# Order of work in a mixture of experts: gates, down projection and output rows ahead of most of the next compaction, scatters ahead of gathers

**Profiler page.** How to read it: one execution, slowest core, us unless ns; L and a number is a source line. 1 busy time by engine, 2 the same in 40 slices (tenths; PEclk the granted TensorE clock), 3 DMA queues, 4 the chain that set the end, 5 groups by cost and what they waited for, 6 DMA issues and landing times. The chain is left out here.

```text
span 2913.2 us, 69931 instructions
## 1 busy us (share of the span) xinstructions
PE 2350.7 (81%) x24628; PEld 1733.1 (59%) x24628; DVE 1902.1 (65%) x4462; ACT 1545.0 (53%) x4232; POOL 1188.5 (41%) x1252
## 2 busy tenths in 40 slices
PE   3999698999759999999699968999875182896265
PEld 1777485777547777777477747677575051554243
DVE  5787537876455555555678744778545972797782
ACT  3888536887336666666588843888543010322111
POOL 2777206776012333332477711777400064110046
PEclk9999899999889999999899979999986586898577
DMA  2111101111101111111211110111003023001012
GB/s 78 35 35 32 52 1 31 35 34 28 45 12 35 35 35 34 32 34 31 59 32 35 32 44 6 33 35 35 20 0 114 0 36 52 2 2 41 18 25 34
DMA packets 77548, 95.47 MB, mean 33 GB/s; under 512 B 13360, under 2 KB 47280, under 8 KB 76464
## 3 DMA queue, kind: packets, MB, share of 16 engines
q1 hardware_dynamic: 65968, 82.91, 11.3%
q0 software_dynamic: 11264, 8.40, 2.2%
HBM read 27.57 MB, written 12.58 MB: 14 GB/s over the span
## 5 line engine op out<-in xcount | busy, mean ns | idle before, releaser
L635 POOL TENSOR_TENSOR t<-t 128x256 f32<-128x256 f32 x256 | 180.5, 727 | 416.4 <-DVE t L546 416.4
L950 POOL TENSOR_TENSOR qk<-t 128x512 f32<-128x512 f32 x128 | 162.1, 1287 | 401.8 <-issue 347.5
L649 POOL TENSOR_TENSOR t<-qn,comb 128x512 f32<-128x512 f32 x256 | 321.8, 1279 | 0.0
L503 ACT ACTIVATE prob<-psS,negmax 128x128 f32<-128x128 f32 x1024 | 278.6, 391 | 0.1
L555 DVE COPY kRs<-psS 128x512 f32<-128x512 f32 x128 | 88.6, 692 | 211.5 <-PE psS L361 211.5
L1748 POOL DMA_INDIRECT xg<-yd,idx x64 | 63.4, 990 | 324.9 <-DVE idx L1884 307.2
L546 DVE TENSOR_TENSOR t<-psF,comb 128x512 f32<-128x512 f32 x256 | 174.0, 680 | 20.2 <-PE psF L338 13.6
L635 POOL TENSOR_TENSOR qk<-t 128x256 f32<-128x256 f32 x256 | 183.1, 738 | 0.0
L510 ACT COPY probT<-psPO 128x512 f32<-128x512 f32 x256 | 148.7, 582 | 63.4 <-PE psPO L390 62.3
L563 DVE TENSOR_REDUCE ss<-sq 128x8 f32<-128x512 f32 x256 | 172.9, 675 | 9.5 <-ACT sq L463 9.5
L1028 POOL COPY ybuf<-H 128x256 f32 (+1 forms) x64 | 25.4, 400 | 370.9 <-PE psPO L1040 188.5
(11 more groups left out here) (300 smaller groups left out, 6593.5 us busy)
## 6 DMA issues: line engine op xcount, KB each, us to landing
VA<-V SPq DMA_DIRECT2D x384, 130.0 KB, 2.4
comb<-in_rope_a SPq DMA_DIRECT2D x4, 1024.0 KB, 6.4
yd<-Z SPq DMA_DIRECT2D x2, 2048.0 KB, 9.0
WA<-in_wqkv SPq DMA_DIRECT2D x4, 768.0 KB, 4.4
E<-in_ew SPq DMA_DIRECT2D x2, 1024.0 KB, 7.3
acc<-X SPq DMA_DIRECT2D x1, 2048.0 KB, 15.9
out_x<-X SPq DMA_DIRECT2D x1, 2048.0 KB, 17.1
W<-in_w SPq DMA_DIRECT2D x4, 384.0 KB, 6.5
```

The lines of the kernel that those rows point to most:

```text
L503: last = nc.scalar.activation(prob[:, q, s, :], psS[:, q, s * P:(s + 1) * P], ACT.Exp, bias=negmax[:, q, s:s + 1])
L635: return nc.gpsimd.tensor_tensor(out[:, a, :, 32 * h:32 * h + 32], x[:, a, :, 32 * h:32 * h + 32], y[:, a, :, 32 - 32 * h:64 - 32 * h], AL ...
L649: last = nc.gpsimd.tensor_tensor(out[:, 1], qn[:, 1], comb[:, u % TPB, x, 1].unsqueeze(1) .to_broadcast([P, HG, HD]), ALU.mult)
L950: last = nc.gpsimd.tensor_tensor(qk2[:, u % 2, :, :, 32 * h:32 * h + 32], t1[:, :, :, 32 * h:32 * h + 32], t2[:, :, :, 32 - 32 * h:64 - 32 ...
```

**Starting point.**

| What | Value |
|---|---|
| Time, median of 3 runs | 2910.06 us (2908.26 to 2917.85) |
| Profiled execution: its time, its span | 2915.01 us, 2913.2 us |
| PE, DVE, ACT, POOL busy, whole span | 81%, 65%, 53%, 41% |
| Gathers (L1748), both mixtures | 64 instructions, 63.4 us busy |
| Scatters (L1758), per mixture | 32 instructions, 1.55 us each at the median |
| Experts of the second mixture | about 2782 to 2910 us of the span |

**Computes.**

```python
def _L1_ffn_ref(x, Wg, W1, W2, W3):
    scores = (x_flat @ Wg.T).T
    top_vals, token_idx = jax.lax.top_k(scores, capacity)       # capacity 512, 8 experts
    token_w = jax.nn.softmax(top_vals, axis=-1)
    xg = x_flat[token_idx]
    h = silu(einsum('eic,ehc->eih', xg, W1)) * einsum('eic,ehc->eih', xg, W3)
    y = einsum('eih,ech->eic', h, W2) * token_w[..., None]
    out = zeros_like(x_flat).at[token_idx.reshape(-1)].add(y.reshape(-1, c))
...
x = x + 0.5 * _L1_ffn_ref(_layernorm(x), ...)
x = x + _L1_attn_ref(_layernorm(x), ...)
x = x + 0.5 * _L1_ffn_ref(_layernorm(x), ...)
```

**Modification.** In each turn, TensorE's `down` comes ahead of three of the four compaction groups instead of ahead of one. VectorE does both gated products after the first group of marks and the output rows of the same expert after the second; the output rows came one turn later before, and one turn of its loop falls away. GpSimd issues each scatter ahead of the gather that is two experts on, where the gather came first before. No instruction is added or removed.

```diff
                     for e in range(EX):
+                        scatter(e)
                         if e + LEAD < EX:
                             gather(e + LEAD)
-                        scatter(e)
...
                         if 1 <= n <= EX:
                             total(n - 1)
+                        if e >= 0:
+                            down(e)
                         if n < EX:
                             compact(n, 1)
                             compact(n, 2)
-                        if e >= 0:
-                            down(e)
-                        if n < EX:
                             compact(n, 3)
...
-                    for e in range(-LEAD, EX + 1):
+                    for e in range(-LEAD, EX):
                         n = e + LEAD
                         if n < EX:
                             ranks(n)
-                        if e >= 1:
-                            out_rows(e - 1)
                         if 1 <= n <= EX:
                             rows(n - 1)
                         if n < EX:
                             marks(n, 0)
+                        if e >= 0:
+                            gated(e, 0)
+                            gated(e, 1)
+                        if n < EX:
                             marks(n, 1)
-                        if 0 <= e < EX:
-                            gated(e, 0)
+                        if e >= 0:
+                            out_rows(e)
                         if n < EX:
                             marks(n, 2)
-                        if 0 <= e < EX:
-                            gated(e, 1)
                         if 1 <= n <= EX:
                             weights(n - 1)
                         if n < EX:
                             marks(n, 3)
```

**After the run.** New time over old: 1.0100, so slower.

| | Before | Changed |
|---|---|---|
| Time, median of 6 runs | 2911.0 us (2908.26 to 2917.85) | 2941.1 us (2933.27 to 2946.04) |
| Ratio, 95% interval | | 1.0100 (1.0081 to 1.0119) |
| Profiled execution: time, span | 2915.01, 2913.2 us | 2933.27, 2931.5 us |
| First mixture, start of gather 0 to start of last scatter | 114.5 us | 129.2 us |
| Second mixture, the same | 114.1 us | 129.7 us |

The change costs 30 us. The two mixtures hold all of it: 14.7 and 15.7 us in the profile. The two spans differ by 18 us only, because in the changed kernel's profiled execution, the fastest of its six, the first gather started at 2319.6 us instead of 2331.9 us, after work that the change doesn't touch.

The account below looks back on a forecast made before the run. GpSimd's instruction stream was taken to bound both mixtures before, a serial TensorE and VectorE turn of 14.0 us after; 5 us lost in each mixture, 10 us in all, gave 2920 us, between 2906 and 2938.

Parts of the forecast that it names:

- The bound before: Both mixtures: GpSimd's instruction stream bounds them, 12.9 us for a turn of four gathers and four scatters, almost without gap.
- The first scatter of a mixture comes some 6 us earlier: GpSimd, second mixture: scatter 0 gains about 6 us, mostly only by exchanging places with gather 2.
- The turn becomes a serial chain above GpSimd's: TensorE and VectorE in each turn: 12.56 us of steps plus 1.2 us estimated, 13.8 us, over GpSimd's 12.9 us.
- The clock adds 0.2 us to a turn: TensorE's turn: 0.2 us added for its lower level, from a mean granted clock of 0.87, making turns of 14.0 us.
- The end of the mixture: Second mixture: scatter 6 waits for rows until 2892.7 us; scatter 7 starts near 2903.6 us, before near 2898.6 us.
- The sum: Both mixtures: 5 us lost in each, 10 us in all, predicted time 2920 us.
- The strongest other way: Both mixtures: serial turn under 12.7 us, GpSimd stays the bound, gather 7 fills one wait; each gains 2.5 us: 2905 us.

**Why the direction was right and the size was not.**

The main cause: in the changed kernel VectorE weights an expert's output rows, which need TensorE's down matmuls, ahead of the last two groups of marks (the one-hot tiles) for a later expert, which don't. VectorE runs in order, so the marks wait for the down matmuls, and TensorE's next turn waits for the marks. A turn, the step from one expert to the next, became one serial path of 15.8 us, above the 12.9 us that GpSimd's DMA issues need. Moving the output rows behind the last marks, and nothing else, took the kernel with the engines' new order and GpSimd's old one from 2947.3 us to 2918.9 us (1.0133 to 1.0015 of the kernel before), and its turn from 15.15 to 12.86 us.

- **The bound before: right.** GpSimd issued without a gap, 12.9 us a turn.
- **The first scatter of a mixture comes some 6 us earlier: right.** It starts 19.05 us after the first gather instead of 24.67 us, 5.6 us earlier. The prediction was also right that this doesn't pay: the five turns behind it lose 14.6 us.
- **The turn becomes a serial chain above GpSimd's: right, and the steps named were those of the chain.** It was put at 13.8 us at the full clock. With four extra 512-column matmuls in TensorE's wait the granted clock stayed at 1.00 and a turn took 15.51 us, with three 14.86 us; less the 2.13 and 1.48 us by which they made that wait longer, both give 13.4 us.
- **The clock adds 0.2 us to a turn: wrong, and this is the step that failed.** It adds 2.4 us. Read off in the changed kernel, the up matmuls take 5.4 to 6.8 us from first to last, 6.1 us in the mean of five turns, where they take 3.7 us at the full clock, because the granted clock falls to the lower level just ahead of them in each turn. The turn says the same: 15.8 us less the 13.4 us above. Of the 2.9 us by which a turn grew, 0.5 us is the serial order at the full clock and 2.4 us the clock. The 0.2 us was set beside the mean clock of 0.87 over the old stretch, with no row that prices it. In the changed kernel TensorE is fed mark by mark for 5 us before the up matmuls, 61% busy and with no wait above 0.7 us, and then they start at half speed; that the fall comes from this feeding is not shown.
- **The end of the mixture: half right.** The forecast was that the last two scatters, 6 and 7 of 0 to 7, wait for their rows. Scatter 6 did, 16.3 us after scatter 5 where 14.0 us were forecast, for the same reason. Scatter 7 waited only 2.43 us for the landing of scatter 6, as before, since its rows were there.
- **The sum.** In the second mixture five turns cost 9.1 us more than forecast, scatter 6 another 2.3 us, scatter 0 another 0.5 us, and scatter 7 gave back 1.2 us: 10.7 us, which with the 5 us forecast makes the 15.7 us lost there.
- **The strongest other way,** that the engines' turn stays under GpSimd's, GpSimd remains the bound and some time is gained, did not come about. With the output rows moved last and GpSimd's old order GpSimd was the bound again, but even there the time was 1.0015 of before, not less.

The trace of the kernel before already held the price of the lower level. In two of its five turns the up matmuls took 5.4 us from first to last, as in these rows of the first and the last of them:

```profile
2843.25 2.08 PE L1804 MATMUL psS<-xgT,E 128*128 128x512 f32 x2 [0.67 <-ACT xgT L1849]
...
2847.59 1.02 PE L1805 MATMUL psF<-xgT,E 128*128 128x512 f32 x2
```

There it cost nothing, since GpSimd set the pace; in a serial turn every part of it counts.

GpSimd's new order, each scatter ahead of the gather two experts on, was no gain in itself: put alone into the kernel before it gave 2915.5 us, 1.0017 (1.0001 to 1.0033). Beside the engines' new order it made no clear difference either: 1.0100 with it and 1.0133 without, with intervals that overlap. It places a gather behind a scatter that may wait, so late rows delay the next gather, and a late gather delays rows two experts on. With the output rows last it left the time at 2925.5 us (1.0053) where the old order gave 2918.9 us (1.0015).

That VectorE's order alone makes the marks wait is plain in the changed kernel's timeline:

```profile
2858.57 0.69 DVE L1904 TENSOR_TENSOR ysb<-psPO,wsl 128x512 f32<-128x512 f32 x1 [0.84 <-PE psPO L1813]
2859.17 1.50 DVE L1877 TENSOR_SCALAR over<-iotab,pos 128x128 bf16<-128x128 bf16 x8
```

VectorE sits idle for 0.84 us until the down matmuls end, and the marks, which need none of them, start behind the output rows. In the kernel before, a group of marks started at 2815.92 us, beside down matmuls that started at 2815.87 us. The Trainium skill, "PSUM — Partial Sum Buffer", section "Engine vs sequencer instructions", says that VectorE's queue is strict first in, first out; these rows agree.

On the clock, the Trainium skill, "TensorE: Matmul & The Clock Gate", section "A second HAM failure mode: psum-queue depth-cycling", tells of a kernel in which short, frequent waits between groups of matmuls make the clock swing between its levels. The changed kernel agrees, with 1.00, 0.51 and 1.00 in one turn and no wait of TensorE above 0.7 us. The run with 20 extra 128-column matmuls in TensorE's wait goes beyond it: there the clock fell to 0.50 with TensorE busy 1.80 of 1.80 us before. Why it falls there stays open.

**What to carry to other kernels.**

On an engine that runs in order, ask of each instruction moved forward what it waits for, and whether anything behind it feeds the next turn; an early consumer of the slowest producer turns two overlapped streams into one chain. When a change turns dense TensorE work into work fed piece by piece, price the dense part behind it at both clock levels from rows of either, not from the mean clock of the old schedule: time at the lower level that an overlap hid comes to light once the path is serial.

**What the runs showed of the hardware that was not expected.**

- The busy time in the profile did not tell where the clock would fall: extra 128-column bf16 matmuls with a new weight load each, at one matmul per 0.16 us and TensorE busy 1.80 of 1.80 us, were followed by a fall to 0.50, while with three or four 512-column f32 matmuls in the same place the clock stood at 1.00 over five turns.
- A 512-column f32 matmul shows as two instructions of 592 ns each at the full clock, which overlap and take 1.0 to 1.1 us together, so its price is not the mean of one row.
